# Giving GpSimd the first weight split, the second half's low terms and an early bias addition in an attention and experts kernel

### What does this kernel compute?

```python
x = x + xattn(layernorm(x), ctx_1024, cos, sin, ..., Wq, Wkv, Wo, bo)
x = x + ffn(layernorm(x), wg, W, b)

def xattn(latents, context, ...):
    lat = layer_norm(latents, ln_lat_g, ln_lat_b)      # [2, 512, 256]
    ctx = layer_norm(context, ln_ctx_g, ln_ctx_b)      # [2, 1024, 256]
    q = heads(lat @ Wq)                                # 16 heads of 64
    k, v = heads(split(ctx @ Wkv))
    k = apply_rope(k, cos, sin)
    attn = softmax(clip(q @ k.T * 64**-0.5, -11, 11))
    return (attn @ v) @ Wo + bo
```

### What does the change do?

On GpSimd the first group's weights are split (a multiplication by a column of ones gives the high part, a subtraction the low part), ahead of the first batch's low subtractions. The low parts of the second batch's four context groups move from VectorE to GpSimd, behind the eight DMAs of the first rotation. The eight additions of bo to x, which stood in pairs behind the DMAs of units 2 to 5, now stand together ahead of the DMAs of unit 1, with one signal. On ScalarE the two casts of the first k stand one place earlier, each between a value copy and the next context group.

```diff
@@ gpsimd
-            pool.wait_ge(x_normed, 2)
+            one = ones[:, 0:1].unsqueeze(2)
+            pool.wait_ge(wqk_loaded, 32)
+            nc.gpsimd.tensor_tensor(wqk_h[:, :, :, :], wqk_raw[:, :, :, :], one.unsqueeze(3).broadcast_to([PART, KT, 2, GW]),
+                                    ALU.mult).then_inc(wqk_high, 1)
+            pool.wait_ge(wqk_high, 1)
+            nc.gpsimd.tensor_tensor(wqk_l[:, :, :, :], wqk_raw[:, :, :, :], wqk_h[:, :, :, :].bitcast(FP32),
+                                    ALU.subtract).then_inc(wqk_split, 1)
+            pool.wait_ge(wv_loaded, 16)
+            nc.gpsimd.tensor_tensor(wv_h[:, :, :], wv_raw[:, :, :], one.broadcast_to([PART, KT, GW]),
+                                    ALU.mult).then_inc(wv_high, 1)
+            pool.wait_ge(wv_high, 1)
+            nc.gpsimd.tensor_tensor(wv_l[:, :, :], wv_raw[:, :, :], wv_h[:, :, :].bitcast(FP32),
+                                    ALU.subtract).then_inc(wv_split, 1)
             for g in range(TURNS):
                 low_turned(0, g)
             for half in range(HALVES):
                 add_swapped(0, half)
+            for g in range(CTX_TURNS):
+                low_turned(1, g)
             pool.wait_ge(x_normed, 2 * BATCH)
             pool.wait_ge(consts_loaded, 80)
+            for t in range(NT):
+                last = nc.gpsimd.tensor_tensor(x_sb[:, t, :], x_sb[:, t, :], bo_b[:, :], ALU.add)
+            last.then_inc(bias_added, 1)
             for w in range(1, UNITS):
                 for half in range(HALVES):
                     add_swapped(w, half)
-                if 2 <= w < 2 + NT // 2:
-                    for t in range(2 * (w - 2), 2 * (w - 2) + 2):
-                        last = nc.gpsimd.tensor_tensor(x_sb[:, t, :], x_sb[:, t, :], bo_b[:, :], ALU.add)
-                    last.then_inc(bias_added, 1)
@@ scalar
-            for g in range(CTX_TURNS):
+            for g in range(TURNS):
                 scale_turned(0, g)
-            high_qk_weights(0)
-            for g in range(CTX_TURNS, TURNS):
-                scale_turned(0, g)
-            high_v_weights(0)
             for n in range(4):
                 copy_cs(n)
...
             inverse_roots(4, slice(0, NTB))
+            high_k(0, 0)
             scale_turned(1, 2)
             copy_v(0, 2)
-            high_k(0, 0)
+            high_k(0, 1)
             scale_turned(1, 3)
             copy_v(0, 3)
-            high_k(0, 1)
@@ vector
             x_stats(1)
-            low_qk_weights(0)
             ctx_stats(1)
-            low_v_weights(0)
             normalise_rows(1)
...
             stats_again(1)
-            low_ctx(0)
-            low_ctx(1)
             normalise_x_again(1)
-            low_ctx(2)
             low_k(0, 0)
-            low_ctx(3)
             low_k(0, 1)
```

More of the change, by code:

```diff
@@ L407, in high_qk_weights @@
                 act.wait_ge(wqk_loaded, 32 * (group + 1))
[L408 to L411, removed]
+                act.wait_ge(wqk_split, group)
+                act.wait_ge(q_done, 2 * group)
+                act.wait_ge(k_done, HALVES * 2 * group)
                 nc.scalar.copy(wqk_h[:, :, :, :], wqk_raw[:, :, :, :]).then_inc(wqk_high, 1)
@@ L415, in high_v_weights @@
                 act.wait_ge(wv_loaded, 16 * (group + 1))
-                if group > 0:
-                    act.wait_ge(wv_split, group)
-                    act.wait_ge(v_done, V_PIECES * group)
+                act.wait_ge(wv_split, group)
+                act.wait_ge(v_done, V_PIECES * group)
                 nc.scalar.copy(wv_h[:, :, :], wv_raw[:, :, :]).then_inc(wv_high, 1)
@@ L621, in normalise_x_again @@
                 last.then_inc(x_normed, 2)
[L623 to L628, removed]
             def split_turned(half, g):
@@ L857, in add_bias @@
                 nc.vector.tensor_tensor(acc[:, t, :], bias_of(t), acc[:, t, :], ALU.add).then_inc(tile_made, 1)
-            dve.wait_ge(bias_added, NT // 2)
+            dve.wait_ge(bias_added, 1)
             x1_stats(0)
```

### What did one profiled run look like?

One profiled execution on the slowest core, in us unless ns is written; L12 is line 12 of the kernel. 1 busy time (PEld: TensorE's weight loads), 2 busy tenths in 40 slices (PEclk: granted clock), 3 DMA queues, 4 the chain that ended last, 5 costly groups with the idle time before them and its releaser, 6 DMA issues.

```text
span 485.8 us, 7076 instructions
## 1 busy us (share of the span) xinstructions
PE 454.2 (93%) x2540; PEld 291.2 (60%) x2540; DVE 402.7 (83%) x684; ACT 239.6 (49%) x322; POOL 136.5 (28%) x166
## 2 busy tenths in 40 slices
PE   0658999999999999999999999999999999999997
PEld 0647655656565555556565655555554656988875
DVE  5799887889898988887898889888878584777866
ACT  1759554656556555556564565556554343512000
POOL 4535313344351705232322415142323200000000
PEclk9979899999999999999999999999999999999999
DMA  8814115123322514052242316041322900000011
GB/s 198 225 65 45 16 19 97 31 37 57 75 45 23 120 12 66 9 122 43 25 85 48 50 17 130 2 67 17 50 44 23 281 23 23 23 1 0 2 43 43
DMA packets 36273, 28.00 MB, mean 58 GB/s; under 512 B 16744, under 2 KB 30064, under 8 KB 36240
## 3 DMA queue, kind: packets, MB, share of 16 engines
q0 software_dynamic: 6320, 8.53, 15.5%
q1 hardware_dynamic: 29920, 19.03, 13.6%
HBM read 17.98 MB, written 1.11 MB: 39 GB/s over the span
## 4 chain that ended last, share of the span: by engine, by line
PE 77%; DVE 10%; ACT 5%; DMA 4%; issue 3%; POOL 1%; SPq 0%; DVEq 0%; ACTq 0%
PE psum L1000 21%; PE psum L987 18%; PE psum L1131 9%; PE psum L948 8%; PE psum L971 6%; PE psum L929 5%; PE psum L1009 3%; DMA k_rot<-k_sin 3%; PE psum L1043 2%; DVE probs L686 2%; DVE psum_acc L697 2%; ACT psum_acc L390 1%; PE psum L1036 1%; DMA attn_T<-in_ctx_dram 1%; DVE bn L574 1%
## 5 line engine op out<-in xcount | busy, mean ns | idle before, releaser
L350 POOL DMA_DIRECT2D k_rot<-k_sin x128 | 112.5, 1494 | 234.7 <-DVE k_rot L656 234.7
L457 ACT ACTIVATE probs<-psum 128x1024 f32<-128x1024 f32 x128 | 126.0, 1024 | 25.3 <-PE psum L987 25.3
L697 DVE TENSOR_TENSOR psum_acc<-psum_acc,probs 128x1024 f32<-128x1024 f32 x96 | 117.4, 1223 | 2.2
L1000 PE MATMUL psum<-probs,v_sb 128*64 128x512 f32 x512 | 116.9, 598 | 0.0
L686 DVE TENSOR_SCALAR probs<-probs 128x1024 f32<-128x1024 f32 x128 | 89.1, 706 | 31.2 <-ACT probs L457 31.2
L1000 PEld LDWEIGHTS psum<-probs,v_sb 128*64 128x64 f32 x512 | 33.9, 136 | 66.3 <-issue 60.3
L987 PE MATMUL psum<-q_hi,k_hi 64*128 64x512 f32 x256 | 57.5, 446 | 4.5 <-ACT probs L457 3.4
L987 PE MATMUL psum<-q_hi,k_lo 64*128 64x512 f32 x256 | 50.9, 393 | 0.0
L987 PE MATMUL psum<-q_lo,k_hi 64*128 64x512 f32 x256 | 50.8, 393 | 0.0
L987 PEld LDWEIGHTS psum<-q_hi,k_hi 64*128 64x128 f32 x256 | 24.0, 184 | 41.5 <-issue 30.3
L971 PE MATMUL psum<-wv_h,ctxT_h 128*128 128x256 f32 x128 | 36.5, 285 | 0.0
(11 more groups left out here) (136 smaller groups left out, 731.2 us busy)
## 6 DMA issues: line engine op xcount, KB each, us to landing
k_rot<-k_sin POOLq DMA_DIRECT2D x128, 64.0 KB, 3.5
rden_b<-rden_scratch SPq DMA_DIRECT2D x32, 128.0 KB, 3.1
attn_T<-in_ctx_dram SPq DMA_DIRECT2D x4, 512.0 KB, 6.9
wqk_raw<-in_L_xattn_Wq_dram SPq DMA_DIRECT2D x8, 256.0 KB, 3.3
wqk_raw<-in_L_xattn_Wkv_dram SPq DMA_DIRECT2D x8, 256.0 KB, 4.2
wv_raw<-in_L_xattn_Wkv_dram SPq DMA_DIRECT2D x8, 256.0 KB, 4.4
W_nat<-in_L_ffn_W_dram SPq DMA_DIRECT2D x1, 2048.0 KB, 12.2
x_sb<-in_x_dram SPq DMA_DIRECT2D x2, 512.0 KB, 4.9
```

The costliest lines, as they stand in the source:

```text
L350: pool.dma_start(k_rot[to, half, :], k_sin[of, half, :], accum_op=ALU.add).then_inc(k_swapped[half], 16)
L457: nc.scalar.activation(probs[:, c % P_SLOTS, :, :], scores[c % 2], ACT.Exp, scale=SCALE).then_inc(exp_done, 1)
L697: nc.vector.tensor_tensor(psum_acc[:, u % 2, :], prev, chunk(c), ALU.add).then_inc(summed, 1)
L1000: last = nc.tensor.matmul(o_ps[head_rows(h), :], v_sb[:, u // 2 % 2, j, at + h * DHEAD:at + (h + 1) * DHEAD], probs[:, c % P_SLOTS, h, :], ...
```

### What were the times without the change?

| What | Value |
|---|---|
| median of the runs | 487.64 us |
| the profiled execution | 487.64 us, span 485.8 us |
| TensorE matmul busy | 454.2 us (93%) |
| VectorE busy | 402.7 us (83%) |
| ScalarE busy | 239.6 us (49%) |
| GpSimd busy | 136.5 us (28%), 112.5 us of it issuing the k_rot DMAs |

### What did the forecast say?

The prediction took the prologue, a relay through GpSimd, to pass its delay on nearly whole, TensorE having next to no idle time from about 50 us. Sum: 487.64 + 5.1 + 0.6 = 493.3 us, range 490 to 497.5.

### Did it help?

The edit cost 1.6% of the run time.

The changed kernel takes 495.94 us (median of 4 runs, 495.11 to 497.58) against 487.72 us for the kernel before on the same chip: a ratio of 1.0165, 95% interval 1.0129 to 1.0201. It is 8.2 us slower. The profiled execution took 496.77 us, with a span of 494.7 us against 485.8.

What follows compares the result with a forecast made beforehand.

Steps and rivals of the forecast that it cites:

- TensorE has no idle time to absorb a delay after 50 us: From about 50 us TensorE has next to no idle, so prologue gains or losses reach the end nearly one for one.
- The weight split takes 7.5 us from about 17 us: In the prologue, GpSimd's split runs to 25 us; six low parts add 7.6, query projection near 33 instead of 28.02.
- absorbed as forecast: Second key projection, held by q_lo at 34.68 us before, absorbs part of the five microseconds and comes near 37.5.
- push the first exp to 53.7 us: End of prologue: late second-half low parts and ScalarE's wait for swapped keys move it from 48.58 us, plus 5 us.
- 5 us of GpSimd's own time: After eight DMA issues of 6.56 us, GpSimd makes the second half's low parts, 5 us more.
- ScalarE would wait for the swapped keys: Ahead of its third and fourth context group, ScalarE waits for swapped keys; no size of its own given.
- The bias additions last to 64 us: Eight additions of 2.65 us each end about when unit 1's DMAs are wanted, costing 0 to 2 us more.
- The sum: Whole kernel: 487.64 + 5.1 + 0.6 = 493.3 us.
- The forecast's 5.1 us for the first exp: Term of the sum for the prologue's delay, up to the first exp: 5.1 us.
- its 0.6 for what follows: Term of the sum after the first exp, 0.6 us, beside 0 to 2 us more for the bias additions.

### Why the direction and the range were right and the path was not

The forecast was 493.3 us, 5.7 slower, with 490 to 497.5 as the range; measured were 495.94 us, 8.2 slower. The main cause of the measured time is that the first exp, the first step of the softmax, comes 8.51 us late (48.58 to 57.09), and the rest of the kernel hands that on: the span grew by 8.9 us. Two delays of about the same worth add up to it.

One was forecast. The weight split stands ahead of the first batch's low parts (a low part is a value less its high part) in GpSimd's list, and the projections that need them come late. VectorE reached its second normalisation of the second batch's x 3.10 us later (43.88 instead of 40.78 us); with the split alone in the kernel before it was 2.5 us (43.27).

The other was not. GpSimd's subtractions for the second batch's low parts, moved beside that normalisation, held VectorE's small operations. Three products of four columns took 4.36, 1.18 and 1.11 us instead of 0.16 each, 6.2 us more. Of these 9.3 us about 0.9 were absorbed, since ScalarE had come to the normalised x 2.1 us after it was made and now came 1.2 us after.

With the low parts back on VectorE and all else kept, the kernel stood 0.78% above the kernel before, and with the weight split undone instead 0.88%, where the full change stands 1.65% above it. With the low parts left on GpSimd but behind a wait until VectorE had finished, the same product took 0.16 us, the first exp came at 52.65 us (4.4 us sooner than in the full change, about 1 us of it there before the wait could act), and the kernel stood 1.01% above.

- *TensorE has no idle time to absorb a delay after 50 us.* Right. From the first exp to the first copy of the attention output it took 23.93 us before and 24.50 after, and that copy and the last one (408.7 to 417.7 us) are both 9.0 to 9.1 us late.
- *The weight split takes 7.5 us from about 17 us and pushes the first query projection near 33 us, the second key projection near 37.5.* Right in place: the split ran 18.04 to 24.91, and the two projections stand at 32.33 and 37.61 us. Part of the delay was absorbed as forecast. With the split alone put into the kernel before, it took 490.99 us, 0.52% more, with the first exp at 51.22. In the full change VectorE was held beside the split too, four normalisations taking 5.78 us instead of 1.38, but the projection waited for GpSimd's last low part, and GpSimd worked without a gap from the split to it (18.04 to 32.27 us).
- *The low parts behind the eight DMAs and ScalarE's earlier wait for the keys push the first exp to 53.7 us.* This step failed. It priced the subtractions at 5 us of GpSimd's own time, and took VectorE's durations from a trace in which GpSimd was not subtracting there. The first exp came at 57.09 us, 3.4 later. GpSimd's low parts were not what was waited for: starting them later made the kernel faster. The trace of the kernel before held a sign: VectorE's low part of the first weights took 2.20 us while GpSimd was subtracting, and the next such operation, at 70.10 us with no subtraction on GpSimd, 1.22 us. With the low parts alone moved in the kernel before, a VectorE operation of four columns took 3.70 us, the first exp stood at 52.41 us, and the kernel took 0.61% more. The Trainium skill says in "SBUF — State Buffer", section "Who interferes with whom", that a VectorE instruction with two SBUF inputs, or one in a 2-port mode, and a GpSimd instruction reading SBUF exclude each other, the later one standing still until the first is done. The trace agrees in the hold, with 4.36 us for a product that takes 0.16 us undisturbed, and in its end: the three held products ended 0.02 to 0.03 us after the second, third and fourth of GpSimd's subtractions. It does not agree in the order everywhere: with the weight split undone the held operation began at 39.46 us and the row of the subtraction only at 40.26, and with the low parts alone moved at 40.35 and 40.90.
- *ScalarE would wait for the swapped keys, since their casts moved ahead of two context groups.* Right as a mechanism and hidden in the changed kernel, where ScalarE waited 0.58 and 0.85 us for them and then 3.50 us for x anyway. It shows once VectorE is no longer held: with the low parts back on VectorE the first exp stood at 53.84 us, against 51.22 with the split alone. The weights' later arrival makes 0.6 us of that (the query projections stood at 33.36 and 32.76); the 1.77 us of waits for keys would explain most of the rest. No run moved the casts alone, so this share is argued and not shown.
- *The bias additions last to 64 us and may hold back the DMAs of unit 1: 0 to 2 us, 0.6 in the sum.* Wrong in kind. At 1.17 us each they ended at 61.2 us and held back no DMA; what they do is slow VectorE. They slowed the first two clips to 1.18 us from 0.69, in the full change as in the kernel with the added wait; in the latter TensorE waited 2.38 us for VectorE's rotation, and the stretch from the first exp to the first output copy took 27.63 us. With the bias put back where it was, the kernel took 495.84 us, a ratio of 1.0128 whose interval overlaps the full change's 1.0165, so inside the full change their share is not separated.
- *The sum.* The forecast's 5.1 us for the first exp measured 8.51, and its 0.6 for what follows 0.4 (8.9 of span less 8.51). That the time still fell into the range is partly luck: the sum charged the second batch's low parts for their own length, for which nothing waited, and had nothing for the hold on VectorE. The split and the low parts alone cost 0.52% and 0.61%, together 1.13% of the 1.65%. But the full change also has the earlier casts of k and the early bias additions: split, casts and bias without the low parts cost 0.78%, which with 0.61% makes 1.39%, and that lies inside the interval of the full change (1.29 to 2.01%). So it is not shown that the parts cost more together than apart. One thing that could make them do so is in the traces: TensorE, which had idled for 5.6 us waiting for x, fell to its lower clock level and stayed there from 52 to 62 us (granted clock 0.50 to 0.51), where in the kernel before it was low for some 3.5 us (0.50 in 50 to 52 us, 0.64 in 52 to 54). How much of the time that makes is open.

The rows of the two stretches (columns: stretch, length, busy us of PE, PEld, DVE, ACT, POOL, granted clock, DMA share, GB/s), first of the kernel before, then of the changed one:

```profile
48.00:60.00 12.00, 10.30 (x54) 7.06 (x56) 9.58 (x13) 7.26 (x9) 3.68 (x4) 0.86 0.13 14
```

```profile
48.00:60.00 12.00, 6.65 (x28) 4.87 (x30) 10.88 (x16) 7.54 (x11) 10.39 (x10) 0.66 0.00 1
```

The two stretches hold different work, so only TensorE's busy time (10.30 against 6.65 us) and the granted clock (0.86 against 0.66) are compared. The time in which GpSimd holds VectorE cannot be seen as idle time in such a row: it stands in the duration of the operation that is held.

### What carries over to other kernels?

Before work goes from VectorE to an idle GpSimd, look at which VectorE operations run in that stretch: if they are small operations on the chain, price each at the length of the GpSimd operation beside it, and not at its own; here 0.16 us became 1.1 to 4.4 us. If the move is wanted anyway, let GpSimd wait until VectorE's chain is done; here that wait took the kernel from 1.65% to 1.01% above the kernel before. And work moved from a late stretch to an early one on the idle engine is not free when the early stretch has no slack: the bias additions slowed the first clips there from 0.69 to 1.18 us each, though what that costs the full change was not separated.

### What did the runs show that I had not expected?

- The stall was longer than one GpSimd operation. GpSimd's low parts take 1.26 us undisturbed, but the second batch's, begun while the eight DMAs were being issued, took up to 3.63 us (median 3.38), and one VectorE product was held for 4.36 us, past the end of one subtraction and to the end of the next. With the same DMAs and no low parts on GpSimd the product took 0.16 us; with the low parts behind the added wait they took 1.46 us (median). So the subtractions are longer in the trace while DMAs are being issued, and VectorE is held for that longer time. That the two together make the long stall is read from the traces; no run kept the low parts there and took the DMAs away.
- An operation with one SBUF input was held as well: 128x4 in 4.41 and 3.70 us instead of 0.25 (it began 0.80 and 0.55 us before the row of the subtraction with which it ended, which is not explained), and four normalisations of 128x256 in 6.86 us instead of 1.38 beside the weight split. The statistics of 128x256 kept their 1.40 us for four throughout.
- Putting a cause right can uncover a second one: the added wait went with a gain of 4.4 us at the first exp, about 1 us of it not its own, and 3.1 us were lost again before the first copy of the attention output.
